# Four fused Flamingo-style layers on eight cores: softmax scaled by a diagonal in the turning matmul, layer 0's values multiplied by rows, layer norms inside the stages that use them

### What is the reference?

```python
def bitnet_linear(x, W, b):                       # layer 0: every linear
    w_scale = max(mean(|W|), 1e-5);  qW = sign(W) * (|W| > 0.5 * w_scale)
    i_scale = max(max(|x|), 1e-8) / 127           # one maximum over all batches
    return clip(round(x / i_scale), -128, 127) @ qW.T * (w_scale * i_scale) + b

# layer 0 attention: d2v, img, txt, att0, att1, f1, f2 are bitnet_linear; two rounds
# (att0, att1) of softmax(fused @ key.T) @ key with key = att(image), added to both
# halves of fused; then f2(gelu(f1([fused, mean of image rows]))) 
# layer 1 attention: 8 heads of 64, 525 keys (361 context, 64 prompt, 100 image)
attn = softmax(q @ k.T * scale);  out = (attn @ v) @ w_out + b_out
# layer 2 attention: 16 heads of 64, 362 keys (one null key), masked
out = layer_norm((softmax(q @ k.T) @ v) @ Wout, g_out)
# layer 3 attention: top 32 keys of each of 4 heads, FiLM, a long convolution,
# a feed-forward of 1024, then layer_norm(xt, g_norm_out, b_norm_out)
# feed-forwards of layers 0, 1, 2: eight experts, top 2 by router
# feed-forward of layer 3 (ternary weights, rows of x quantised to int8):
gate = silu(bitlinear(x, w_gate)); up = bitlinear(x, w_up); out = bitlinear(gate * up, w_down)

for l in range(4):
    x = x + tanh(g_xattn[l]) * xattn_l(layernorm(x), ctx)
    x = x + tanh(g_ffn[l]) * ffn_l(layernorm(x))
```

### Which lines change?

It has six parts. (1) In all three softmax attentions the exponentials are no longer scaled; ACT (layer 0) or POOL (layers 1, 2) writes a 100 x 100 diagonal of the reciprocals instead, and PE multiplies each chunk by it, where it transposed the chunk before. (2) In `l0_rounds` the values by rows are not transposed from the key matrix but multiplied anew in fp16 from the quantised image and the quantised weights; scale and bias go into the copies behind. The halves of `fused` are added in four pieces, no longer in sixteen, and the softmax leaves PSUM in one copy where there were two. (3) In `l0_front` one rounding in each linear goes from ACT to POOL, the diagonal on DVE behind each maximum goes (PE multiplies the column of maxima, broadcast, by the identity), the averages go to POOL in the next stage, and one sum of absolute weights goes from ACT to DVE. (4) Weights are rounded by scaling and clamping, with conversion to fp16 doing the rounding: two operations where there were three; layer 3's are all rounded in layer 2's attention, three pieces a pair where there were two. (5) The layer norms are inside the stages that use them, and the two small stages with masks are gone. (6) `f3_main` rounds in conversions to fp16, without the passes that add MAGIC.

```diff
@@ attention (layers 1 and 2), PE
-                        last = pe.transpose(c.psum[0:width, TURNED[h], n * S:(n + 1) * S],
-                                            a.exp[:, 2 * (p % RING_X) + h, lo:lo + width], c.ident[0:S, 0:S])
+                        last = pe.matmul(c.psum[0:width, TURNED[h], n * S:(n + 1) * S],
+                                         a.exp[:, 2 * (p % RING_X) + h, lo:lo + width],
+                                         a.diag[:, 2 * (p % 2) + h, :], start=True, stop=True)
@@ attention, POOL
-                    x = a.exp[:, 2 * (p % RING_X) + h, 0:keys]
-                    pool.tensor_scalar(x, x, a.rsum[:, 2 * p + h:2 * p + h + 1], 1.0, ALU.mult, ALU.mult)\
-                        .then_inc(attn, 1)
+                    if p >= 2:
+                        pool.wait_ge(turned, 2 * p + h - 3)
+                    pool.tensor_scalar(a.diag[:, 2 * (p % 2) + h, :], c.ident[0:S, 0:S],
+                                       a.rsum[:, 2 * p + h:2 * p + h + 1], 1.0, ALU.mult, ALU.mult).then_inc(attn, 1)
                 if ffn is not None:
...
-                    for _ in range(2):
+                    for _ in range(3):
                         next(ffn.rounding)
@@ l0_rounds, ACT
-                    act.activation(a.kv_tok[0:KEYS0, i % 4, 0:2, :],
-                                   bank[0:KEYS0, 0:2 * P].rearrange("p (n e) -> p n e", e=P), ACT.Copy)
-                    act.activation(a.kv_tok[0:LAST, i % 4, 2, :], bank[0:LAST, 2 * P:3 * P], ACT.Copy)\
-                       .then_inc(ktaken, 1)
+                    act.activation(a.kv_tok[0:KEYS0, i % 4], c.psum[0:KEYS0, K0[i % 2], 0:3 * P]
+                                   .rearrange("p (n e) -> p n e", e=P), ACT.Copy,
+                                   scale=a.value_prods[0:KEYS0, i // G:i // G + 1]).then_inc(ktaken, 1)
...
-                    act.activation(a.exp[:, j % 3, :], a.exp[:, j % 3, :], ACT.Copy, scale=a.rsum[:, j:j + 1])\
+                    if j >= 2:
+                        act.wait_ge(turned, j - 1)
+                    act.activation(a.diag[:, j % 2, :], c.ident[0:S, 0:S], ACT.Copy, scale=a.rsum[:, j:j + 1])\
                        .then_inc(attn, 1)
@@ l0_rounds, PE
                 for n, (lo, w) in enumerate(CHUNKS0):
-                    last = pe.transpose(c.psum[0:w, K0[i % 2], n * P:(n + 1) * P], kv_at(i)[:, lo:lo + w],
-                                        c.ident[:, :])
+                    at = (i % G) * M + lo
+                    for k in range(KD):
+                        last = pe.matmul(c.psum[0:w, K0[i % 2], n * P:(n + 1) * P], a.q[:, k, at:at + w],
+                                         a.att[i // G][:, k, :], start=(k == 0), stop=(k == KD - 1))
...
                     for n, (lo, w) in enumerate(CHUNKS0):
-                        last = pe.transpose(c.psum[0:w, T0[j % 2], n * S:(n + 1) * S], a.exp[:, j % 3, lo:lo + w],
-                                            c.ident[0:S, 0:S])
+                        last = pe.matmul(c.psum[0:w, T0[j % 2], n * S:(n + 1) * S], a.exp[:, j % 3, lo:lo + w],
+                                         a.diag[:, j % 2, :], start=True, stop=True)
@@ l0_front
-def spread_peak(c, dve, link, pe_done, count, own, diagonal, diag_ready, amax, bank=SIDE):
-
-    dve.tensor_scalar(diagonal, c.ident[:, :], own, None, ALU.mult).then_inc(diag_ready, 1)
-    dve.wait_ge(pe_done, count)
-    link(dve.tensor_reduce(amax, c.psum[:, bank, SPREAD], AX.X, ALU.max))
+def spread_peak(c, pe, own, bank=SIDE):
+
+    return pe.matmul(c.psum[:, bank, SPREAD], own.broadcast_to([P, P]), c.ident[:, :], start=True, stop=True)
...
-    MIX = ["dve", "act", "dve", "act", "dve", "act", "dve", "dve"]
+    MIX = ["dve", "act", "dve", "pool", "dve", "act", "dve", "dve"]
...
-                dve.tensor_reduce(c.l0_avg[:, :, 2 * p:2 * p + 2],
-                                  big[:, :, at].rearrange("p k (b m) -> p k b m", m=M), AX.X, ALU.add)\
-                   .then_inc(averaged, 1)
@@ round_weights (POOL)
-    width = raised.shape[1]
+    width = 1024
...
-        link(eng.tensor_scalar(t, w[:, lo:hi], inverse, MAGIC, ALU.mult, ALU.add))
-        link(eng.tensor_scalar(t, t, MAGIC + 1.0, MAGIC - 1.0, ALU.min, ALU.max))
-        last = eng.tensor_scalar(out[:, lo:hi], t, -MAGIC, 1.0, ALU.add, ALU.mult)
+        link(eng.tensor_scalar(t, t, inverse, 1.0 / UNIT, ALU.mult, ALU.min))
+        last = eng.tensor_scalar(out[:, lo:lo + t.shape[1]], t, -1.0 / UNIT, 1.0, ALU.max, ALU.mult)
@@ experts: the norms are part of the stage (the same in f3_main, with the output norm of layer 3)
+            for norm in norms:
+                norm.vector(dve)
             router.vector(dve, chain(dve, linked), logits, diff_ready, exp_ready, routed)
...
-    layer_norm(c, "f2_ln", c.x, c.xn, c.xn_t)
+    norm = RowNorm(c, c.x[:, 0, :], c.xn[:, 0, :], c.xn_t)
@@ f3_main, DVE and ACT
-            link(dve.tensor_scalar(x_tmp, xn, inv, MAGIC, ALU.mult, ALU.add))
-            dve.tensor_scalar(x_q, x_tmp, MAGIC, 127.0, ALU.subtract, ALU.min).then_inc(quantized, 1)
+            dve.tensor_scalar(x_q, xn, inv, None, ALU.mult).then_inc(quantized, 1)
...
-            dve.wait_ge(shifted, 1)
-            dve.tensor_scalar(h_q, h, MAGIC, 127.0, ALU.subtract, ALU.min).then_inc(hidden, 1)
+            dve.tensor_scalar(h_q, h, h_inv, None, ALU.mult).then_inc(hidden, 1)
...
-            act.wait_ge(inv_ready, 1)
-            act.activation(h, h, ACT.Identity, scale=h_inv, bias=c.magic[0:S, :]).then_inc(shifted, 1)
```

More of the change, by code:

```diff
@@ L282, in preload @@
     act.activation(c.spare_cells[:, cell:cell + 1], c.eps, func)
[L285 to L336, removed]
-            preload(c, act, ACT.Sqrt)
[L338 to L372, removed]
@@ new lines, with __init__, signals, vector @@
+class RowNorm:
+    SIGNALS = ("var", "std", "norm", "turned", "act_took", "dve_took", "row_chain")
+    def __init__(self, c, src, dst, dst_t=None, into=None):
+        self.c, self.src, self.dst, self.dst_t, self.into = c, src, dst, dst_t, into
+    def signals(self, sems):
+        (self.var_ready, self.std_ready, self.normed, self.turned, self.act_took, self.dve_took,
+         self.linked) = sems
+    def vector(self, dve):
+        c, link = self.c, chain(dve, self.linked)
+        mv, rstd = c.ln_mv[:, 0, :], c.ln_rstd[:, 0:1]
+        link(dve.bn_stats(c.ln_stats[:, 0, :], self.src))
+        dve.bn_aggr(mv, c.ln_stats[:, 0, :]).then_inc(self.var_ready, 1)
+        dve.wait_ge(self.std_ready, 1)
+        link(dve.reciprocal(rstd, rstd))
+        dve.tensor_scalar(self.dst, self.src, mv[:, 0:1], rstd, ALU.subtract, ALU.mult).then_inc(self.normed, 1)
+        dve.wait_ge(self.normed, 1)
+        if self.into is not None:
+            gate, row_gain, row_bias = self.into
+            xn, x = self.dst, c.x[:, 0, :]
+            link(dve.tensor_tensor(xn, xn, c.row(row_gain)[0:S], ALU.mult))
+            if row_bias is not None:
+                link(dve.tensor_tensor(xn, xn, c.row(row_bias)[0:S], ALU.add))
+            link(dve.scalar_tensor_tensor(x, xn, gate[0:S], x, ALU.mult, ALU.add))
+        if self.dst_t is not None:
+            dve.wait_ge(self.turned, 2)
+            dve.tensor_copy(self.dst_t[:, 1, :], c.psum[:, 1, 0:S]).then_inc(self.dve_took, 1)
+    def scalar(self, act, first=True):
+        c = self.c
+        if first:
+            preload(c, act, ACT.Sqrt)
+        act.wait_ge(self.var_ready, 1)
+        act.activation(c.ln_rstd[:, 0:1], c.ln_mv[:, 0, 1:2], ACT.Sqrt, bias=c.eps[0:S, :]).then_inc(self.std_ready, 1)
+        if self.dst_t is not None:
+            act.wait_ge(self.turned, 1)
+            act.activation(self.dst_t[:, 0, :], c.psum[:, 0, 0:S], ACT.Copy).then_inc(self.act_took, 1)
+    def tensor(self, pe):
+        c = self.c
+        keep(c, pe, 6, 10)
+        pe.wait_ge(self.var_ready, 1)
+        keep(c, pe, 6, 10)
+        pe.wait_ge(self.std_ready, 1)
+        keep(c, pe, 6, 8)
+        pe.wait_ge(self.normed, 1)
+        if self.dst_t is None:
+            keep(c, pe, 6, 8)
+            return
+        for k in range(KD):
+            pe.transpose(c.psum[:, k, 0:S], self.dst[:, k * P:(k + 1) * P], c.ident[0:S, 0:S])\
+              .then_inc(self.turned, 1)
+        keep(c, pe, 6, 6)
+        pe.wait_ge(self.act_took, 1)
+        pe.wait_ge(self.dve_took, 1)
@@ L375, in ternary_sums, with norm_signals, give_signals @@
+def norm_signals(norms):
+    return [f"{name}{n}" for n in range(len(norms)) for name in RowNorm.SIGNALS]
+def give_signals(norms, sems):
+    size = len(RowNorm.SIGNALS)
+    for n, norm in enumerate(norms):
+        norm.signals(sems[n * size:(n + 1) * size])
 def ternary_sums(dve, c, weights):
@@ L462, in columns @@
     def columns(self, ap, b):
+        if len(ap.shape) == 4:
+            return ap[0:self.rows, b // 2, :, (b % 2) * M:(b % 2 + 1) * M]
         return ap[0:self.rows, :, BATCH[b][0]:BATCH[b][1]]
@@ L606, in _, with chain_of @@
             n_spread = [0]
```

(125 more changed lines are left out.)

254 lines of the change are left out of this document (120 added, 134 removed).

### Where does the old version spend its time?

The page is one execution under the profiler, slowest core; times in us unless marked ns, Lnnn a source line. Parts: engine busy times, 40 slices in busy tenths (PEclk is TensorE's granted clock), DMA queues, the critical chain, the costliest instruction groups (busy, mean ns, idle before and its releaser), DMA issues. The chain is left out here.

```text
span 447.2 us, 8514 instructions; the slowest of 8 cores (437.4 to 447.2 us)
## 1 busy us (share of the span) xinstructions
PE 377.3 (84%) x2998; PEld 287.4 (64%) x2998; DVE 286.8 (64%) x1163; ACT 201.7 (45%) x469; POOL 81.1 (18%) x132
## 2 busy tenths in 40 slices
PE   1787567998687998989889999998998686999884
PEld 0553334886386887854468999535467656986773
DVE  4779874998846899967544996441654546906043
ACT  1186976874439649314543201324642433221531
POOL 1013605870000000000130000000781735000000
PEclk9999576999978999999999999989999898999997
DMA  8998032019980466491000189993000000000000
GB/s 183 324 322 266 6 88 103 0 36 333 326 273 1 179 235 245 177 348 43 0 1 1 35 303 325 343 343 155 2 3 2 0 1 1 2 1 1 0 4 9
DMA packets 6211, 56.17 MB, mean 126 GB/s; under 512 B 1128, under 2 KB 1592, under 8 KB 2712
## 3 DMA queue, kind: packets, MB, share of 16 engines
q1 hardware_dynamic: 6168, 55.62, 37.2%
HBM read 55.52 MB, written 0.10 MB: 124 GB/s over the span
## 5 line engine op out<-in xcount | busy, mean ns | idle before, releaser
L152 PE MATMUL psum<-ident_b,ones_b 128*128 128x128 bf16 x961 | 66.5, 228 | 12.4 <-PEq L93 5.9
L152 PEld LDWEIGHTS psum<-ident_b,ones_b 128*128 128x128 bf16 x961 | 60.0, 102 | 19.7 <-issue 8.6
L1280 PEld LDWEIGHTS psum<-xn_t,slots 128*128 128x128 f32 x544 | 65.2, 194 | 1.8
L1280 PE MATMUL psum<-xn_t,slots 128*128 128x100 f32 x544 | 65.0, 276 | 0.0
L1298 PE MATMUL psum<-slots,work 128*100 128x256 f32 x208 | 52.5, 396 | 6.8 <-ACT work L1335 3.2
L1564 POOL TENSOR_SCALAR work<-work 100x362 f32<-100x362 f32 (+1 forms) x24 | 14.5, 617 | 213.0 <-DVE work L1631 212.5
L1298 PEld LDWEIGHTS psum<-slots,work 128*100 128x100 f32 x208 | 33.6, 173 | 17.9 <-issue 5.0
L1990 DVE SCALAR_TENSOR_TENSOR work<-work 128x128 f32<-128x128 f32 x200 | 43.3, 284 | 0.1
L282 ACT ACT_TABLE_LOAD x20 | 25.7, 1283 | 17.6 <-PEq L93 17.4
L499 PE MATMUL psum<-work 128*128 128x361 f16 (+1 forms) x96 | 26.0, 435 | 5.4 <-ACT slots L478 3.0
L1679 ACT ACTIVATE work<-psum 128x100 f32<-128x100 f32 (+5 forms) x41 | 15.3, 421 | 22.7 <-PE psum L205 22.7
(11 more groups left out here) (398 smaller groups left out, 735.9 us busy)
## 6 DMA issues: line engine op xcount, KB each, us to landing
slots<-in_f_experts SPq DMA_DIRECT2D x8, 2048.0 KB, 11.5
slots<-in_f_experts SPq DMA_DIRECT2D x8, 1536.0 KB, 7.7
slots<-in_l SPq DMA_DIRECT2D x2, 2048.0 KB, 13.2
slots<-in_f SPq DMA_DIRECT2D x2, 2048.0 KB, 13.5
slots<-in_l SPq DMA_DIRECT2D x1, 4074.0 KB, 23.1
ctx_all_t<-in_l SPq DMA_DIRECT2D x1, 2624.0 KB, 22.1
ctx_all_t<-in_ctx_t SPq DMA_DIRECT2D x4, 541.5 KB, 9.5
slots<-in_w SPq DMA_DIRECT2D x1, 2048.0 KB, 24.2
```

Source lines behind the costliest of these rows:

```text
L152: pe.matmul(c.psum[:, bank, 0:P], c.ones_b[:, :], c.ident_b[:, :], start=True, stop=True)
L1280: last = pe.matmul(c.psum[:, bank, j * S:(j + 1) * S], w[:, k, (f0 + j) * P:(f0 + j + 1) * P], c.xn_t[:, k, :], start=(k == 0), stop=(k == ...
```

### How long did it take before?

| | |
|---|---|
| median of 3 runs | 449.83 us (446.07 to 449.92) |
| the profiled execution's own time | 449.01 us |
| its span, slowest core (core 2) | 447.2 us |
| spans of the eight cores | 437.4 to 447.2 us |
| busy on that core: PE, DVE, ACT, POOL | 377.3, 286.8, 201.7, 81.1 us |
| `l0_front` and what precedes it | 0 to about 71 us |
| `l0_rounds` | about 71 to 107 us |
| layer 1 attention, layer 2 attention | about 215 to 241, 312 to 341 us |
| last stage (`f3_main`) | about 431 to 445 us |

### What was expected?

The prediction took PE as the limit in layer 0's rounds, with no room in layer 2's attention. Diagonals cost 13.5 us, savings were 11: 449.8 + 13.5 - 11 = 452 us, 8 times in 10 between 443 and 458.

### Faster or slower?

Change in run time: +10.3%.

The kernel after takes 494.86 us (median of 4 runs, 494.04 to 496.26), 1.103 times the time before, with a 95% interval of 1.097 to 1.109. That is 45 us more, and far outside the range of the prediction.

A forecast was written before the change was run, and what follows sets the result against it.

The forecast's parts named there:

- the rounding: Beside layer 2's router: rounding that no longer slows DVE there, a gain of 0.4 us.
- the averages: In the front: the averages go from DVE, counted with other edits in a gain of 3.5 us.
- The diagonals: Three attentions: real matmuls replacing transposes on PE cost +6 us in layer 0, +5 in layer 2, +2.5 in layer 1.
- The front: Up to layer 0's rounds: a 0.89 us rounding leaves ACT in each of three linears, DVE work goes; 3.5 us gained.
- the barriers: Whole kernel: eight stages fewer, most barriers nearer to 0.5 us, one 1.23; 5 us gained for all.
- the last stage: Last stage: loses a pass of ACT and one of DVE, 1.5 us gained.
- two smaller terms: 0.7 us gained in layer 0's feed-forward, and 0.4 from rounding no longer slowing DVE beside layer 2's router.
- The stated rival: PE: diagonals near transpose pace or hidden by slack, costing 5 us; shorter POOL waits; 443 us; faster by over 1%: 0.30.

### Why was the prediction wrong?

The prediction was 452 us, within 443 to 458; the kernel took 494.86.

**The main cause: the form of POOL's operations.** The change rounds weights on POOL with two operations where there were three. The prediction had no term for what these cost POOL: of the rounding it counted only 0.4 us gained by DVE, and of the averages, which also went to POOL, only what they leave behind on DVE. This is the step that failed. The old pairs, (mult, add), (min, max) and (add, mult), take 0.61 to 0.69 us for 128 x 512 elements; the new ones, (mult, min) and (max, mult), take 2.00 and 1.93 us. With them exchanged for (mult, mult by 1.0) and (min, max), which write the same numbers, the kernel after takes 449.65 us in place of 494.86: 45.2 us of the loss; the kernel before took 447.71 us beside that run, so about 2 us remain. With the new pairs kept and the numbers scaled from about 2^-24 to about 1 (so that it leaves out the rounding to -1, 0 and 1) a single run takes 494.95 us, so fp16 below its normal range does not matter. The other way about, the kernel before with nothing changed but a multiplication by 1.0 dropped, so that the last of the three is add alone, goes from 447.6 to 465.9 us, and that operation from 0.62 to 1.49 us.

The trace of the kernel before had a warning. Its groups show mult alone on POOL (first row, layer 3) beside (mult, add) (second row), the slower over fewer partitions:

```profile
L2265 POOL TENSOR_SCALAR work<-rows 100x512 f32<-100x512 f32 x2 | 3.1, 1572 | 0.2
L2321 POOL TENSOR_SCALAR ctx_all_t<-ctx_all_t,t_sums 128x512 f32<-128x512 f32 x4 | 2.8, 694 | 0.4
```

**How the pace reached the time.** POOL was idle for most of the kernel before, so its work looked free. It has two deadlines. In layer 0's rounds it must round the feed-forward's weights, and now also average the image, ahead of the barrier. The rounds ended at 103 us; POOL's rounding ended at 109.8 and its averaging, 13.3 us of additions, at 123.4, and 20 us were spent waiting. With the fast pairs the rounding ends at 78.5 us and the averaging at 92.3, and nothing waits. In layer 2's attention POOL writes the diagonals and does three operations of rounding for each pair of heads: 0.67 + 3 x 2.0 with the gaps makes 6.8 us, where PE needs 3.5. The stage went from 29.0 to 61.3 us. PE waited, and its granted clock, which was 1.00 in this attention before the change, was 0.72 on the mean (between its levels of 1.2 and 2.4 GHz); in five of the eight pairs the twelve turning matmuls took 2.73 us where they take 1.51 at the full clock. That lengthens the stage only behind its last diagonal, by about 2 us, since POOL never waits for PE there.

The Trainium skill, "GPSIMD Engine Reference", section 4.1 "Engine selection", has operations of one input on this engine as "roughly line-rate". By that the new rounding would be as fast as the old; the trace agrees for four pairs, 1.2 to 1.35 ns a column over 512 columns, and not for (mult, min) and (max, mult), 3.9 and 3.8 ns, nor for add alone, 2.9, and the measurement decides.

**The diagonals were sized right by the instruction and too high by the stage.** The prediction had them at 13.5 us: 6 in layer 0's rounds, 5 in layer 2, 2.5 in layer 1. A round did go from 1.91 to 2.27 us (+0.36, predicted +0.35), layer 1's attention from 22.7 to 25.0 us (+2.3), and a pair of heads in layer 2, once POOL was fast, from 2.87 to 3.50 us (+0.63, predicted +0.65). But this pace holds for three of the seven steps from pair to pair in layer 2, and the stage grew by 3.2 us, not 5; the rounds grew by 4.1 us, not 6, once the 5.3 us of a collision told below are taken off. That makes about 9.7 us in all. With the softmax scaled and transposed again on top of the fast pairs the kernel took 444.19 us, only 5.5 us less. Part of the cost comes back there: with three operations of rounding for each pair of heads POOL is the limit in layer 2 without the diagonals (33.5 us against 32.2), since scaling 362 columns takes it 0.57 us and writing a diagonal 0.35. The rest of the difference isn't separated from the clock and from the collision told below.

**The front was sized too low, the barriers and the last stage too high.** 3.5 us were given for the front; it gives 7.6, 71.5 to 63.9 (8.2 in the run with the fast pairs). Which of its edits gave them was not tried. 7.6 us were given for the barriers, the last stage and two smaller terms. With POOL's pairs exchanged, the parts outside the front, the rounds and the attentions are shorter by 0.9, 1.0 and 3.5 us, 5.4 in all. The wait ahead of the last stage, 1.23 us, is gone.

**One cost that no term had.** In the rounds sixteen additions of halves on DVE became four, and the averages of the image went from DVE to POOL. With the fast pairs these two meet: POOL adds 128 x 2880 elements from 78.4 us on, DVE's addition of 400 columns takes 5.10 us in place of 0.57, and PE waits 3.5 us for it. Three rounds take 5.3 us more; PE's granted clock is 0.74 in the two behind the wait. With POOL's additions left out the kernel takes 442.12 us in place of 449.65; 1.5 us of these 7.5 are first rounds at a higher clock, and the rest beyond the 5.3 was not traced. The Trainium skill, "SBUF — State Buffer", section "Who interferes with whom", says that a DVE instruction with two SBUF inputs contends with a GpSimd instruction that reads SBUF; this trace agrees. In the kernel after this cost is absent, since POOL's additions run when the rounds have ended.

**What the rest of the sum was worth.** With the pairs exchanged the kernel took 449.65 us against 452 predicted, 1.9 us above the kernel before where about 2 were forecast. That is luck and no credit to the sum. By the slowest cores of the kernel before and of that run (447.2 and 448.6 us) the diagonals were 4 us too dear, the gain of the front 5 us too small, that of the barriers and the last stage 2 us too large, and the 5.3 us of the collision were missing. The stated rival (443 us) was about cheap diagonals on PE, and of POOL it expected only shorter waits; nothing in the prediction had POOL slower.

What stays open: why these pairs are slow. The runs show which forms are, not what in POOL's program makes them so. It also wasn't tried whether (mult, min) is slow with a constant in place of a column of scalars, nor (mult, min) and (max, mult) one without the other.

### What carries over to other kernels?

Price an operation on POOL by a row with the same pair of ALU operations, not by its count or its size: when a change writes a pair that no row of the trace has, that is the first thing to measure. A single operation is a form of its own: leaving out a multiplication by 1.0 cost 18 us here. Look at each stage for the deadline of an engine that seems idle: what it must have finished at the barrier, and what it does for each step of the engine that sets the pace. A run that exchanges one form for an equal one is cheap, and here it told the whole 45 us. When an engine is made faster, look at what its work then falls beside: with the fast pairs POOL's additions met one of DVE's, which in the kernel after they came too late to meet.

### What did the runs show of the hardware that was not expected?

- POOL's `tensor_scalar` over fp32 has fast and slow forms. For 128 x 512, median or mean where nothing disturbs it: (min, max) 0.61 us, (add, mult) 0.62, (mult, mult) 0.69, (mult, add) 0.69; add alone 1.49, (max, mult) 1.93, (mult, min) 2.00. For 128 x 722 mult alone takes 2.79 us and (mult, mult by 1.0) 1.27. A second operation that does nothing makes it faster, for mult and for add. A fast form can still be held up: one (mult, mult) of 512 columns took 3.14 us in the front.
- Numbers near 2^-24 in fp32 and fp16 outputs below the normal range cost POOL nothing: 3.797 us against 3.794 for 1024 columns with fp32 output, 3.635 in both with fp16 output.
- A DVE addition of two SBUF operands was held for nearly the whole of a POOL addition that began 0.6 us earlier: 5.10 us in place of 0.57, the POOL operation being 5.29 us long. On five cores of another run DVE's addition began 0.3 to 1 us before POOL's and took 0.76 to 1.42 us.
